# Fp4 feed-forward of a transformer tower: the middle values are turned ahead of the gate and up products of a later tile, and a product of VectorE stands two steps later

**Profiler page.** How to read it: one execution, slowest core, us unless ns; L and a number is a source line. 1 busy time by engine, 2 the same in 40 slices (tenths; PEclk the granted TensorE clock), 3 DMA queues, 4 the chain that set the end, 5 groups by cost and what they waited for, 6 DMA issues and landing times. The chain is left out here.

```text
span 2136.9 us, 24507 instructions
## 1 busy us (share of the span) xinstructions
PE 1824.9 (85%) x8480; PEld 1009.9 (47%) x8548; DVE 1450.6 (68%) x2814; ACT 858.8 (40%) x1496; POOL 269.0 (13%) x349
## 2 busy tenths in 40 slices
PE   7779989795388999969999988878868998899797
PEld 6534545442362333334455565556634554444365
DVE  5377787546958777659875466778766665499725
ACT  1245445358616666631121124411145556522332
POOL 3001112100001111111000000000003445200200
PEclk9889999898698999979999999999989999999899
DMA  6143121000014222300000010000024232000000
GB/s 220 37 95 77 38 74 46 1 0 0 10 52 103 73 68 59 102 16 0 1 1 1 0 45 1 20 1 0 1 83 97 59 89 80 1 0 0 0 10 30
DMA packets 88861, 85.02 MB, mean 40 GB/s; under 512 B 13717, under 2 KB 83875, under 8 KB 88484
## 3 DMA queue, kind: packets, MB, share of 16 engines
q1 hardware_dynamic: 88740, 83.46, 14.2%
HBM read 62.44 MB, written 20.97 MB: 39 GB/s over the span
## 5 line engine op out<-in xcount | busy, mean ns | idle before, releaser
L1233 ACT ACTIVATE a_pt<-a_ps 128x512 f32<-128x512 f32 (+1 forms) x608 | 327.2, 579 | 270.5 <-PE a_ps L661 132.7
L966 DVE TENSOR_REDUCE a_nmf<-a_ps 128x2 f32<-128x1024 f32 (+2 forms) x224 | 253.7, 1145 | 83.0 <-PE a_ps L644 41.5
L644 PE MATMUL a_ps<-a_ks_,a_qs 96*128 96x512 bf16 (+3 forms) x768 | 255.3, 345 | 44.6 <-DVE a_nmf L966 12.1
L661 PE MATMUL a_ps<-a_qs,a_ks_ 128*128 128x512 bf16 (+3 forms) x711 | 229.0, 328 | 3.5 <-POOL a_qs L1283 1.9
L2116 PE MATMUL m_r_ps<-m_wq,m_r_xfb 128*128 128x512 f32 x384 | 174.8, 602 | 1.8 <-DVE m_r_prod L2456 1.8
L682 PE MATMUL a_ps<-a_pt,a_vsb 128*32 128x512 f32 (+3 forms) x1536 | 163.6, 498 | 7.4 <-POOL a_pt L1290 4.3
L661 PEld LDWEIGHTS a_ps<-a_qs,a_ks_ 128*128 128x128 bf16 x768 | 75.2, 98 | 178.8 <-ACT a_pt L1233 83.8
L1283 POOL COPY a_qs<-a_mrow 32x2048 bf16<-32x2048 bf16 x48 | 91.6, 1909 | 533.9 <-ACT a_mrow L1171 533.7
L956 DVE CUSTOM_DVE_ANT_0 a_ps<-a_ps,a_maskb 128x128 f32<-128x128 f32 (+3 forms) x256 | 118.8, 520 | 38.4 <-PE a_ps L644 29.5
L644 PEld LDWEIGHTS a_ps<-a_ks_,a_qs 96*128 96x128 bf16 x768 | 74.9, 99 | 120.2 <-DVE a_nmf L966 43.1
L3208 PE MATMUL i_s_ps<-i_s_xfb,i_wx 128*128 128x512 f32 x256 | 115.1, 592 | 0.0
(11 more groups left out here) (490 smaller groups left out, 3462.5 us busy)
## 6 DMA issues: line engine op xcount, KB each, us to landing
a_qs<-a_scratch SPq DMA_DIRECT2D x288, 64.0 KB, 2.9
a_ks_<-a_scratch SPq DMA_DIRECT2D x288, 64.0 KB, 3.0
a_scratch<-a_hib SPq DMA_DIRECT2D x48, 128.0 KB, 1.8
a_scratch<-a_midb SPq DMA_DIRECT2D x48, 128.0 KB, 1.8
a_scratch<-a_lob SPq DMA_DIRECT2D x48, 128.0 KB, 1.7
tok_x1b<-in_xT SPq DMA_DIRECT2D x2, 2048.0 KB, 10.1
m_wq<-in_m_wqkv SPq DMA_DIRECT2D x1, 3072.0 KB
tok_x0b<-in_xT SPq DMA_DIRECT2D x4, 512.0 KB, 7.1
```

What stands on the lines that cost most here:

```text
L644: mm = nc.tensor.matmul(s.ps[:, bank, o:o + W], qs[x.g][0:R, j * T + t * P:j * T + (t + 1) * P], ks[x.g][0:R, j * T:j * T + W], start=True ...
L661: mm = nc.tensor.matmul(s.ps[:, bank, o:o + W], ks[x.g][:, j * T + kt * P:j * T + (kt + 1) * P], qs[x.g][:, j * T + q0:(j + 1) * T], start ...
L966: nc.vector.tensor_reduce(nm[x.par][:, first:first + n_], scores, AX.X, ALU.max).then_inc(s["mx"], 1)
L1233: nc.scalar.activation(to, copy_rows(s.ps[:, bank, 0:heads * (T - q0)], T - q0), ACT.Exp).then_inc(s["ex"], 1)
```

**Starting point.**

- median of 3 runs: 2134.83 us (2134.49 to 2134.97)
- the profiled execution, its own time: 2138.99 us
- its span: 2136.9 us
- TensorE busy over the span: 85%
- VectorE busy: 68%
- ScalarE busy: 40%
- mean granted TensorE clock: 0.935 of full

**Task.**

```python
def fp4_quant_dequant(x):
    xb = x.reshape(shape[:-1] + (shape[-1] // BLOCK, BLOCK))       # BLOCK = 16
    scale = jnp.max(jnp.abs(xb), axis=-1, keepdims=True) / 6.0
    scale = jnp.maximum(scale, jnp.float32(1e-12))
    xn = xb / scale
    idx = jnp.searchsorted(_MID, jnp.abs(xn))
    q = _GRID[idx] * jnp.sign(xn) * scale
    return q.reshape(shape)

def fp4_linear(x, w):
    return jnp.einsum('bsk,nk->bsn', fp4_quant_dequant(x), fp4_quant_dequant(w))
```

**Patch.** There are two edits. The first splits `down`: T becomes a function of its own, `turn_hidden`, and stands ahead of G in TensorE's list, while D stays behind G. ScalarE's list is put in the matching order, with the copies of T ahead of the silu. The second moves VectorE's product(i+1,0) from ahead of step 5 to ahead of step 7. No instruction is added or removed, and no wait is dropped; three source lines fewer make the line numbers behind `fp4_ffn`'s ScalarE part smaller.

```diff
-                        if step == 5 and i + 1 < NP:
+                        if step == 7 and i + 1 < NP:
                             product(i + 1, 0)
...
                 for i in range(NP + 1):
-                    if i + 1 < NP:
-                        silu(i + 1, 0)
-                    if i:
-                        turned_hidden(i - 1, 0)
-                    if i + 1 < NP:
-                        silu(i + 1, 1)
-                    if i:
-                        turned_hidden(i - 1, 1)
+                    for u in range(2):
+                        if i:
+                            turned_hidden(i - 1, u)
+                        if i + 1 < NP:
+                            silu(i + 1, u)
...
-                def down(i, u):
+                def turn_hidden(i, u):
                     m = 2 * i + u
...
                     last.then_inc(s["ht"], 1)
+
+                def down(i, u):
+                    m = 2 * i + u
                     pe.wait_ge(s["hf"], m + 1)
...
                 for i in range(NP + 1):
-                    if i + 1 < NP:
-                        gate_up(i + 1, 0)
-                    if i:
-                        down(i - 1, 0)
-                    if i + 1 < NP:
-                        gate_up(i + 1, 1)
-                    if i:
-                        down(i - 1, 1)
+                    for u in range(2):
+                        if i:
+                            turn_hidden(i - 1, u)
+                        if i + 1 < NP:
+                            gate_up(i + 1, u)
+                        if i:
+                            down(i - 1, u)
                     if i + 2 < NP:
                         turn_x(i + 2)
```

**Estimate beforehand.** TensorE's list was taken to bound the pair, 19.77 us, with VectorE close behind. Savings of 3.5 at the start, 11.5 over four pairs and 1.1 after X(7) made 16.1: 2134.83 - 16.1 = 2118.7 us, range 2115.0 to 2124.5.

**Effect.** New time over old: 0.9924, so faster.

| | before | after |
|---|---|---|
| median | 2135.47 us (6 runs, 2134.49 to 2138.59) | 2119.53 us (6 runs, 2117.82 to 2122.85) |
| profiled execution, its own time | 2138.99 us | 2117.82 us |
| ratio of the two | | 0.9924, 95% interval 0.9912 to 0.9937 |

The same kernel was measured once more in the experiments, beside another 17 runs of before: 2118.75 us against 2136.92, ratio 0.9912 (0.9895 to 0.9929). The forecast was 2118.7 us, and a saving of 16.1. The median came out 15.9 lower in the first comparison and 18.2 lower in the second.

The account below looks back on a forecast made before the run.

Parts of the forecast that it names:

- TensorE's list sets the pair, and T ahead of G saves 2 x 1.11: Each pair: TensorE's order sets 19.77 us; each of two T costs 0.66 instead of 1.77, saving 2.22 us.
- The pair, 16.89: New time from X to X on TensorE: 16.89 us instead of 19.77, saving 2.88 us.
- The 0.19 behind X: Part of the hole between X and G that stays after T fills it: 0.19 us, while 0.65 goes.
- VectorE keeps up, without a wait: In each pair VectorE needs 16.59 us, 0.3 less than 16.89, and drifts to where neither engine waits.
- The start, 3.5 saved by X(3): Start of the stage: X(3) comes at 1433.0 instead of 1436.46, saving 3.5 us, low clock at G(1,1) included.
- The stand of 3.85: TensorE's idle time ahead of G(1,1), 3.85 us, expected to bring the low clock there and not at G(2,0).
- The wait at G(2,1): At the stage's start G(2,1) waits 1.3 us for product(2,0).
- The sum: Whole stage: 3.5 at the start, 11.5 over four pairs and 1.1 after X(7), 16.1 us saved.
- The high clock at the start: Rival, chance 0.20: the clock stays high through the stage's start; saved 18.7 us, time 2116.1.
- VectorE as a bound with a wait in every pair: Rival, chance 0.15: a pair takes 18.2 us, saving 1.6 each; 11 us in all, time 2123.8.
- Giving back: Rival, chance 0.08: later stages lose up to 8 us to low clock; 2127 to 2131 us.
- Slower: Rival, chance 0.02: product(i+1,0) holds TensorE in every pair, a pair takes 23.4 us; 18 us slower, 2153.

Follow-up runs that it names:

- the filled stand: Changed kernel with 30 unread identity transposes issued between G(1,0) and G(1,1), where TensorE stands 3.76 us; median 2120.94 us, ratio to before 0.9917.
- product(1,0) early: Changed kernel with only product(1,0) put back ahead of step 5, later products ahead of step 7; median 2121.78 us, ratio 0.9929.

**Why the prediction was right, step by step.**

- **TensorE's list sets the pair, and T ahead of G saves 2 x 1.11.** Right. T costs 0.66, as taken from the earlier trace rows.
- **The pair, 16.89.** It is 16.69. The term mis-sized is D: I let it hold TensorE 2.69, as in the earlier trace rows, but that D starts behind a wait. Without one it takes 1452.92 - 1450.34 = 2.58, and there are two. The 0.19 behind X stayed, as said.
- **VectorE keeps up, without a wait.** Right, but closer than worked out: the pair got shorter than my figure and VectorE's 16.59 did not, so the slack is 0.1 and not 0.3. The second edit's share in the pair is 0.11 us, since without it the chain through the product takes 16.79.
- **The start, 3.5 saved by X(3).** From the first X to X(3), 55.97 us became 51.13: 4.8. The stand of 3.85 came as 3.76 and cost the clock, as forecast, but G(1,1) took 6.50 and not 7.71. I had taken the price from G(2,0) before, whose low stretch lasted 7 us. If the kernel before had a short one in other executions, X(3) would come some 1.7 us earlier there, and the start would save 3.1 and not 4.8. That is an estimate, from the 1.7 that 3.4 us of low clock cost elsewhere in these runs. The working also missed a wait. G(2,0) needs product(1,1), and by my own times that ended at 1416.7, after the 1416.06 at which I let G(2,0) start; it shows as 0.77. The wait at G(2,1) was 0.51 instead of 1.3.
- **The sum.** Four pairs saved 79.08 - 66.73 = 12.35 (forecast 11.5). X(7) to the end of G(7,1) took 1508.37 - 1494.27 = 14.10 instead of 15.31, so 1.2 (1.1). Behind G(7,1) it was 0.3 (nothing). With the start's 4.8 that is 18.7 for the stage against 16.1. (Where the working says that with a high clock "the sum" is 2.5 us smaller, it is the time that is smaller; the saving is 2.6 larger, as the rival has it.)
- **From the stage to the median.** Nothing was to be given back. In the profiles 1.6 was. So 2118.7 against 2119.53 is closer than its steps were, and that closeness is luck: 2.6 too little in the stage stands against 1.6 given back and a before whose median wandered from 2134.83 to 2138.23 between sets of runs.
- **The rivals.** The high clock at the start didn't come. VectorE as a bound with a wait in every pair didn't come, but VectorE's extra instruction shows that one more of 0.9 us is enough for it (pair 17.51). By the Trainium skill's page "Perfetto Trace Analysis", section "Identifying the Most-Contended Engine", headroom on TensorE is judged by its weight loads, and beside them by the share of its peak rate that it reaches, which the prediction left out and isn't worked out here. The weight loads stand at 12.32 of 16.69 us, 74%, and yet the pair grew as soon as TensorE got T(i,0) twice. Here the gaps between its products told more than that share. "Giving back" came with 1.6 us, far short of the 8 at its end; that rival's 2127 to 2131 didn't follow from its own 8 us either, which end at 2118.7 + 8 = 2126.7. "Slower" didn't come: inside the pairs TensorE never waits for the product.

Still open is what decides whether a stand of some 1 to 2 us costs the clock, and what decides how long the clock then stays low. The same rows at the end of the stage went both ways (the filled stand against the changed kernel), and no experiment here controls either.

**What to carry to other kernels.**

Where an engine issues a short step, waits for another engine to move its result, and then uses it, put the next tile's long independent work between the two, and put the other engine's list in the same order; done on one engine only it made this kernel slower. Cost such a step by the start-to-start time where nothing is waited for, and do so for its neighbours too: a group that no longer starts behind a wait gets about 0.1 us shorter itself. When two engines' work in a pair comes within a tenth of a microsecond, as here, the next saving must take from both.

**What the runs showed of the hardware that was not expected.**

- The price of a long stand differed by a factor of two. After 3.62 us the granted clock was low for about 7 us in the kernel before, and for under 4 us in the first edit alone and with product(1,0) early. After 3.76 us it was low for under 4 us too (G(1,1) took 6.50 us), after 4.76 us for nearly 7 (7.84 us). A hole of 0.68 us behind the stand went with the long stretch in one case and was missing in the other, so it doesn't explain both.
- In three places a stretch of 3.4 us at the low level cost 1.6 to 1.7 us: at G(1,1), where 6.50 us stand against 4.8 at the high level, at D(7,0) with the stand filled, and behind the stage. Ahead of the stage the same kernel differed by 4.8 us between two executions; behind it the piece was 582.0 to 590.8 us in kernels whose instructions there are the same. A change of a few us in such a kernel is measured better on its own stage in the trace than on the whole, with the granted clock of the stage read beside it.
